# The subtract-and-multiply of the second layer norm, moved from VectorE to GpSimd

## Chip, cores, metric

The kernel runs on all 8 cores of one Trainium2 chip. Each core does 16 of the 128 graphs on its own; there is no traffic between cores. The metric is the device time in microseconds (us) of the slowest core, median over runs.

## What is computed

Four blocks follow each other on x (128 graphs, 128 nodes, 384 features, float32), each with a residual and a layer norm:

```python
x = _layernorm(x + _L0_gnn_ref(x, ..., adj))   # attention, 6 heads of 64
x = _layernorm(x + _L1_gnn_ref(x, adj, ...))   # graph attention, 12 heads of 32
x = _layernorm(x + _L2_gnn_ref(x, ..., adj))   # as L0
x = _layernorm(x + _L3_gnn_ref(x, adj, ...))   # as L1

def _layernorm(x, axis=-1, eps=1e-05):
    m = jnp.mean(x, axis=axis, keepdims=True)
    v = jnp.var(x, axis=axis, keepdims=True)
    return (x - m) / jnp.sqrt(v + eps)
```

A graph attention block ends with

```python
feat_out = jax.nn.elu(feat_out)
gate = jax.nn.sigmoid(feat_in @ H_w.T + H_b)
return gate * feat_out + (1.0 - gate) * feat_in
```

The change touches the layer norm behind it, that of L1 and L3.

## The kernel before, in words

A unit is one graph in one of two passes: units 0 to 15 do L0 and L1 for the core's 16 graphs, units 16 to 31 do L2 and L3 for the same graphs. One unit works on tiles of 128 nodes (partitions) by 384 features. Its result goes to DRAM (`mid` after the first pass, `out` after the second), and the second pass loads it again.

The work of a unit is cut into stages. Each of the five instruction queues (PE is TensorE, ACT is ScalarE, DVE is VectorE, POOL is GpSimd, SP issues the DMAs) runs the stages in an order that a table of the program gives word by word (`PE_STEPS`, `ACT_STEPS`, `DVE_STEPS`, `POOL_STEPS`, `SP_STEPS`): `gat_norm@14` is the stage gat_norm of unit 14. Six to eight units are under way at once. A queue works strictly in the order of its table; between engines, semaphores are waited for.

Stages that matter here, in the order in which a unit passes them:

- Attention: `scores` (PE, L662), `att_max` (DVE, L988, reads the scores S in PSUM), `att_exp` (ACT, L842), `att_reciprocal` (DVE, L995, writes rT), `att_divide` (POOL, L1158, two of 128x384, on pT), `probs_T`, `context`, `out_proj` (PE, L669, L683, L588 to L590), `att_sum` and statistics (DVE, L1005 to L1015), `att_rstd` (POOL, L1164 and L1166, writes rs), `att_norm` (DVE, L1021, writes y).
- Graph attention: `h_proj`, `gate_proj` (PE, L588 to L590), `h_tanh` (ACT, L875, writes th), `h_bias` (DVE, L1034, writes ha and so frees a PSUM bank), `src_dst_product` (POOL, L1174, 128x768, writes hw), `src_dst_terms` (DVE, L1050, reads hw), `src_dst_parts` (POOL, L1184 to L1190, four small ones that split the terms into three bfloat16 pieces), `src_dst` (PE, L725, reads the pieces), `src_dst_out` (DVE, L1060), a small DMA, `logits` (PE, L732), `leaky` (ACT, L880), `mask` (DVE, L1068), `gat_max` (DVE, L1077, writes mG), `gat_exp` (ACT, L891), `gat_probs_T`, `weighted_T` (PE, L742, L756), `weighted_T_out` (ACT, L906, writes oT), `o_back` (PE, L766), `gat_divide`, `elu`, `elu_less_y` (DVE, L1092, L1098, L1103; ACT, L915 between the first two).
- The gate and the second norm: `gate_weight`, `gate_product`, `gated_sum` (POOL, L1197, L1203, L1208, on `tail`), `gat_stats`, `gat_mean_var` (DVE, L1108, L1114), `gat_rstd` (POOL, L1212 adds eps to the variance, L1214 raises it to -1/2, both 128x1), `gat_norm` (DVE, L1119: `tail` minus the mean times the reciprocal deviation, 128x384 float32 in SBUF, in place), `store` (SP), which waits for the norm. `gat_mean_var` of a unit also waits for the norm of two units before, since mv2 and rs2 have two slots.

Two more stages turn up beside them: `x_T_low` (DVE, L971) and `weight_low` (DVE, L965), which subtract a rounded copy from the full value; in the first pass the first has both its inputs in SBUF, the second always has.

Of the kernel before, what the change touches and what calls it, by code (L numbers as in the profile page):

```python
# [219 lines left out]
src_dst_terms@4 att_stats@5 gat_stats@1 att_mean_var@5 gat_mean_var@1 gat_reciprocal@2 gate_bias@4 att_norm@5  # L220
src_dst_out@4 gat_norm@1 att_max0@7 att_max1@7 context_low@6 gat_divide@2 att_reciprocal@7 elu@2 y_T_low@5
elu_less_y@2 gat_reciprocal@3 mask0@4 gat_max0@4 gat_stats@2 mask1@4 gat_mean_var@2 gat_max1@4 v_bias@8 h_bias@5
x_T_low@12 gat_norm@2 att_sum@6 mask2@4 src_dst_terms@5 att_stats@6 gat_max2@4 att_max0@8 att_mean_var@6 att_max1@8
src_dst_out@5 gat_divide@3 att_norm@6 gate_bias@5 elu@3 elu_less_y@3 y_T_low@6 context_low@7 mask2@5 x_T_low@13
gat_max2@5 gat_stats@3 att_reciprocal@8 gat_mean_var@3 h_bias@6 v_bias@9 gat_reciprocal@4 att_sum@7 att_stats@7
mask1@5 gat_norm@3 gat_max1@5 gat_divide@4 mask0@5 src_dst_terms@6 gat_max0@5 elu@4 att_mean_var@7 elu_less_y@4
src_dst_out@6 gate_bias@6 att_norm@7 gat_stats@4 gat_mean_var@4 y_T_low@7 att_max0@9 gat_norm@4 context_low@8 mask1@6
att_max1@9 gat_max1@6 h_bias@7 mask2@6 att_reciprocal@9 gat_max2@6 x_T_low@14 src_dst_terms@7 mask0@6 att_sum@8
gat_max0@6 att_stats@8 v_bias@10 att_mean_var@8 src_dst_out@7 gat_reciprocal@5 att_norm@8 gate_bias@7 y_T_low@8
# [1037 lines left out]
```

## Time and profile before

| | |
|---|---|
| median of 3 runs | 581.01 us (580.78 to 582.14) |
| the profiled execution | 582.36 us; its slowest core (core 2) spans 580.5 us, the others 574.6 to 579.6 |
| mean granted TensorE clock, 8 cores | 0.978 to 0.987 |
| PE (TensorE matmuls) | busy 540.2 us, 93% of the span, 5185 instructions |
| DVE (VectorE) | busy 476.9 us, 82%, 1242 |
| ACT (ScalarE) | busy 477.5 us, 82%, 1741 |
| POOL (GpSimd) | busy 307.1 us, 53%, 486 |

The page of the profile is of the slowest core. A matmul's end is modelled and matmuls overlap, so 93% is not TensorE at its peak. The profile's view by slices has TensorE at nine tenths or ten from 75 us to 520 us; before it are the loads of weights, behind it the last units drain. From about 317 to 511 us the trace repeats itself every 32.35 us, two units at a time: six such periods. The chain that ended last runs over VectorE for 34% of the span, TensorE 23%, GpSimd 13%, ScalarE 8%.

### The profile page before, as it was taken

The page shows a single profiled execution, that of the slowest core. Times are in us where ns is not written, and L with a number is a line of the kernel's source. Part 1 is how long each engine was busy: PE and PEld are TensorE (multiplying, and loading weights), DVE is VectorE, ACT ScalarE, POOL GpSimd, SP SyncE. Part 2 cuts the span into 40 slices and gives each one's busy share as a digit, 9 for nine tenths or more (in the row PEclk, how much of TensorE's full clock was granted, in tenths as well). Part 3 has the DMA queues.
Part 4 walks back from the last instruction along what each step waited for, and adds up shares of the span by engine and source line. Part 5 has one row for each costly group of instructions (what it writes and reads, how often), then busy time and mean ns, then how long its engine had stood idle before and what let it go on. Part 6 is the DMA issues. An engine that isn't in the chain of part 4 may idle for free.

```text
span 580.5 us, 15935 instructions; the slowest of 8 cores (574.6 to 580.5 us)
## 1 busy us (share of the span) xinstructions
PE 540.2 (93%) x5185; PEld 487.7 (84%) x5185; DVE 476.9 (82%) x1242; ACT 477.5 (82%) x1741; POOL 307.1 (53%) x486
## 2 busy tenths in 40 slices
PE   8769999999989999989999999999999999999873
PEld 8768988898888898978898989899898989887652
DVE  1565578898988888997979899897989899899973
ACT  1364598998889899998989899898979899898792
POOL 0032455565654656765565736565564647457633
PEclk9788999999999999999999999999999999999978
DMA  7764110101100011100100000100100000000000
GB/s 218 206 220 158 32 39 18 44 29 56 29 29 16 29 31 40 60 29 1 45 15 29 30 29 17 43 15 30 29 16 30 31 29 29 16 16 16 16 30 28
DMA packets 15553, 26.46 MB, mean 46 GB/s; under 512 B 3056, under 2 KB 13552, under 8 KB 15472
## 3 DMA queue, kind: packets, MB, share of 16 engines
q1 hardware_dynamic: 15040, 23.68, 12.9%
q10 hardware_dynamic: 432, 1.77, 1.0%
q8 instruction: 43, 0.70, 0.5%
q14 instruction: 38, 0.31, 0.2%
HBM read 18.85 MB, written 6.29 MB: 43 GB/s over the span
## 4 chain that ended last, share of the span: by engine, by line
DVE 34%; PE 23%; issue 15%; POOL 13%; ACT 8%; DMA 5%; SPq 1%; DVEq 0%; POOLq 0%; ACTq 0%
DVE W L1068 4%; ACT L L891 4%; DVE S L988 3%; PE W L588 3%; POOL pT L1158 3%; PE W L590 3%; PE W L589 3%; DVE mG L1077 3%; DMA xT<-in_xT 2%; POOL tail L1203 2%; DMA ws<-in_L_gnn_Wf 2%; POOL tail L1208 2%; PE W L742 2%; DVE tail L1119 2%; PE W L756 2%
## 5 line engine op out<-in xcount | busy, mean ns | idle before, releaser
L891 ACT ACTIVATE L<-W,mG 128x128 f32<-128x128 f32 x384 | 139.6, 401 | 18.6 <-DVE mG L1077 18.0
L891 ACT ACTIVATION_READ_ACCUMULATOR L<-W,mG 128x1 f32 x384 | 92.5, 241 | 0.0
L1158 POOL TENSOR_TENSOR pT<-pT,rT 128x384 f32<-128x384 f32 x64 | 54.1, 865 | 49.0 <-DVE rT L995 49.0
L1068 DVE COPY_PREDICATED_SCALAR W<-nota,masked 128x512 f32 x96 | 70.7, 740 | 5.7 <-ACT W L880 5.7
L842 ACT ACTIVATE pT<-S,mT 128x128 f32<-128x128 f32 x192 | 68.7, 383 | 4.6 <-DVE mT L988 4.3
L1174 POOL TENSOR_TENSOR hw<-th,rows 128x768 f32<-128x768 f32 x32 | 58.8, 1837 | 19.1 <-ACT th L875 18.6
L1077 DVE TENSOR_REDUCE mG<-W 128x4 f32<-128x512 f32 x96 | 65.5, 683 | 1.0
L742 PE MATMUL W<-ident,L 128*128 128x128 f32 x384 | 59.1, 277 | 6.0 <-ACT L L891 4.4
L880 ACT ACTIVATE W<-W 128x512 f32<-128x512 f32 x96 | 59.4, 626 | 4.0 <-PE W L732 3.9
L899 ACT ACTIVATE ptG<-W 128x512 f32<-128x512 f32 x96 | 58.1, 628 | 2.4 <-PE W L742 2.3
L742 PEld LDWEIGHTS W<-ident,L 128*128 128x128 f32 x384 | 45.5, 142 | 14.8 <-issue 7.7
L1203 POOL TENSOR_TENSOR tail<-gate,tail 128x384 f32<-128x384 f32 x32 | 32.8, 1025 | 44.3 <-DVE tail L1103 44.2
L1153 POOL TENSOR_TENSOR x<-x,rows 128x384 f32<-128x384 f32 x32 | 32.3, 1014 | 37.8 <-DMA rows<-in_rows 27.3
L988 DVE CUSTOM_DVE_ANT_0 S<-S,nota 128x128 f32<-128x128 f32 x192 | 49.6, 318 | 1.8 <-PE S L662 1.5
L842 ACT ACTIVATION_READ_ACCUMULATOR pT<-S,mT 128x1 f32 x192 | 42.5, 221 | 0.0
L732 PE MATMUL W<-sel,sd 99*128 99x512 bf16 x96 | 34.8, 383 | 2.2 <-DVE ha L1034 1.6
L850 ACT ACTIVATE ptT<-S 128x384 f32<-128x384 f32 x64 | 32.4, 525 | 3.6 <-PE S L669 3.5
L662 PEld LDWEIGHTS S<-kT,qT 64*128 64x128 f32 x384 | 24.5, 191 | 11.7 <-issue 11.4
L662 PE MATMUL S<-kT,qT 64*128 64x128 f32 x384 | 30.7, 294 | 3.8 <-issue 3.8
L669 PE MATMUL S<-ident,pT 128*128 128x128 f32 x192 | 31.6, 278 | 2.3 <-POOL pT L1158 2.0
L1208 POOL TENSOR_TENSOR tail<-y,tail 128x384 f32<-128x384 f32 x32 | 32.7, 1021 | 1.3
L1108 DVE BATCH_NORM_STATS2 st<-tail 128x6 f32<-128x384 f32 x32 | 17.6, 551 | 18.3 <-POOL tail L1208 18.3
(164 smaller groups left out, 1910.9 us busy)
## 6 DMA issues: line engine op xcount, KB each, us to landing
x<-in_x SPq DMA_DIRECT2D x16, 192.0 KB, 2.4
mid<-tail SPq DMA_DIRECT2D x16, 192.0 KB, 1.9
x<-mid SPq DMA_DIRECT2D x16, 192.0 KB, 2.3
out<-tail SPq DMA_DIRECT2D x16, 192.0 KB, 1.9
xT<-in_xT SPq DMA_DIRECT2D x13, 192.0 KB, 2.4
ws<-in_L_gnn_Wf SPq DMA_DIRECT2D x2, 576.0 KB, 8.4
ws<-in_L_gnn_W SPq DMA_DIRECT2D x2, 576.0 KB, 8.4
ws<-in_L_gnn_H_w SPq DMA_DIRECT2D x2, 576.0 KB, 8.5
```

Source lines behind the costliest of these rows:

```text
L662: done = mm(S4[:, b, f, :], qT[64 * b:64 * b + 64, v // 2 % NQ, f, v % 2, :], kT[64 * b:64 * b + 64, v // 2 % NQ, f, v % 2, :], start=True ...
L742: done = tr(ps[:, i * 128:(i + 1) * 128], L[:, v % NL, GB * t + i, :], ident[:, :])
L842: done = av(pT[:, s, :], S4[:, b, s % 3, :], ACT.Exp, bias=mT[:, s:s + 1], scale=-1.0, accum_out=lT[:, s:s + 1])
L880: av(z_, z_, ACT.Prelu, alpha=0.2).then_inc(a_w[t], 1)
L891: done = av(L[:, v % NL, a, :], bank[f"logits{t}", v][:, i * 128:(i + 1) * 128], ACT.Exp, bias=mG[:, v % NG, a:a + 1], accum_out=lG[:, v % ...
L899: av(ptG[:, v % NPG, GB * t:GB * t + GB, :], four(bank[f"gat_probs_T{t}", v][:, :]), ACT.Copy).then_inc(a_ptG[t], 1)
L988: done = vec.tensor_tensor_reduce(s_, s_, nota[:, v % GRAPHS, :], FAR, 3.0e38, ALU.add, ALU.min, mT[:, s:s + 1])
L1068: vec.copy_predicated(four(bank[f"logits{t}", v][:, :]), nota[:, v % GRAPHS, :].unsqueeze(1).to_broadcast([128, GB, 128]), masked[:, :].un ...
L1077: vec.tensor_reduce(mG[:, v % NG, GB * t:GB * t + GB], four(bank[f"logits{t}", v][:, :]), AX.X, ALU.max, negate=True).then_inc(d_mG[t], 1)
L1158: g.tensor_tensor(p_, p_, bc(rT[:, 3 * b:3 * b + 3], 128), ALU.mult).then_inc(g_pn[b], 1)
L1174: g.tensor_tensor(hw[:, :, :], th[:, :].unsqueeze(1).to_broadcast([128, 2, D]), wsd[:, half(v), :].rearrange("p (s n) -> p s n", s=2), ALU ...
L1203: g.tensor_tensor(t_, gate[:, v % NGATE, :], t_, ALU.mult).then_inc(g_op, 1)
```

## The change

The stage gat_norm goes from VectorE's table to GpSimd's, where it stands directly behind gat_rstd of the same unit, for all 32 units. Its semaphore is named after the new engine; `store` and `gat_mean_var` wait for that one. All other stages stand in the order in which they stood, on all five queues.

```diff
@@ DVE_STEPS (pieces)
-v_bias@30 context_low@28 y_T_low@27 gat_divide@24 att_reciprocal@29 gat_norm@23 elu@24 elu_less_y@24 gat_stats@24
-gat_mean_var@24 mask2@26 gat_max2@26 gat_norm@24 h_bias@27 src_dst_terms@27 gat_reciprocal@25 mask0@26 gat_max0@26
...
@@ POOL_STEPS (a piece)
-gate_product@0 gated_sum@0 gat_rstd@0 att_divide1@5 att_divide0@5 src_dst_product@3 src_dst_parts@3 att_rstd@4
+gate_product@0 gated_sum@0 gat_rstd@0 gat_norm@0 att_divide1@5 att_divide0@5 src_dst_product@3 src_dst_parts@3
...
@@ SP
             def store(v):
-                sp.wait_ge(d_res, v + 1)
+                sp.wait_ge(g_res, v + 1)
...
@@ DVE
             def gat_mean_var(v):
                 dve.wait_ge(d_st2, v + 1)
                 if v > 1:
-                    dve.wait_ge(d_res, v - 1)
+                    dve.wait_ge(g_res, v - 1)
                 vec.bn_aggr(mv2[:, v % 2, :], st2[:, v % 2, :]).then_inc(d_mv2, 1)
-
-            def gat_norm(v):
-                dve.wait_ge(g_rs2, v + 1)
-                t_ = tail[:, v % NTAIL, :]
-                vec.tensor_scalar(t_, t_, mv2[:, v % 2, 0:1], rs2[:, v % 2, :], ALU.subtract, ALU.mult).then_inc(d_res, 1)
...
@@ POOL
+            def gat_norm(v):
+                pool.wait_ge(g_rs2, v + 1)
+                t_ = tail[:, v % NTAIL, :]
+                g.tensor_scalar(t_, t_, mv2[:, v % 2, 0:1], rs2[:, v % 2, :], ALU.subtract, ALU.mult).then_inc(g_res, 1)
```

The queues of PE, ACT and SP have the same instructions in the same order. In the pieces below st2, mv2, ve2 and rs2 are the statistics, mean and variance, variance plus eps, and reciprocal deviation of the second norm; the lines of VectorE's stages are the same in both kernels down to L1114, those of GpSimd's are 5 lower in the changed one.

**VectorE inside a period** (around the norm of unit 14; units 16, 18, 20, 22 and 24 look the same). Before:

```order
L1114 BN_AGGR mv2<-st2 128x2
L1068 COPY_PREDICATED W3<-nota,masked 128x512
L1077 TENSOR_REDUCE mG<-W3 128x4
L1119 TENSOR_SCALAR tail<-tail,mv2,rs2 128x384
L1034 TENSOR_TENSOR ha<-W2,rows 128x384
L1050 TENSOR_REDUCE terms<-hw 128x24
L1085 RECIPROCAL rG<-lG 128x12
```

Now:

```order
L1114 BN_AGGR mv2<-st2 128x2
L1068 COPY_PREDICATED W3<-nota,masked 128x512
L1077 TENSOR_REDUCE mG<-W3 128x4
L1034 TENSOR_TENSOR ha<-W2,rows 128x384
L1050 TENSOR_REDUCE terms<-hw 128x24
L1085 RECIPROCAL rG<-lG 128x12
```

The norm is gone; h_bias and the reduction of hw follow directly on gat_max.

**GpSimd at the same place.** Before:

```order
L1212 TENSOR_SCALAR ve2<-mv2 128x1
L1214 TENSOR_TENSOR rs2<-ve2,mhalf 128x1
L1174 TENSOR_TENSOR hw<-th,rows 128x768
L1184 CAST pieces<-terms 128x2x12
L1186 TENSOR_TENSOR rest<-terms,pieces 128x24
```

Now:

```order
L1207 TENSOR_SCALAR ve2<-mv2 128x1
L1209 TENSOR_TENSOR rs2<-ve2,mhalf 128x1
L1214 TENSOR_SCALAR tail<-tail,mv2,rs2 128x384
L1169 TENSOR_TENSOR hw<-th,rows 128x768
L1179 CAST pieces<-terms 128x2x12
```

The norm now stands ahead of the product hw, which VectorE's reduction waits for.

**GpSimd in unit 8**, before the periods set in (units 7, 9 and 12 have the same order here). Before:

```order
L1214 TENSOR_TENSOR rs2<-ve2,mhalf 128x1
L1184 CAST pieces<-terms 128x2x12
L1186 TENSOR_TENSOR rest<-terms,pieces 128x24
L1188 CAST pieces<-rest 128x2x12
L1190 TENSOR_TENSOR pieces<-rest,pieces 128x2x12
L1164 TENSOR_SCALAR ve<-mv 128x1
```

Now:

```order
L1209 TENSOR_TENSOR rs2<-ve2,mhalf 128x1
L1214 TENSOR_SCALAR tail<-tail,mv2,rs2 128x384
L1179 CAST pieces<-terms 128x2x12
L1181 TENSOR_TENSOR rest<-terms,pieces 128x24
L1183 CAST pieces<-rest 128x2x12
L1185 TENSOR_TENSOR pieces<-rest,pieces 128x2x12
L1159 TENSOR_SCALAR ve<-mv 128x1
```

The norm stands ahead of the four small instructions that make the pieces for TensorE.

## Rows read from the trace of the kernel before

**Rows 1.** Stretches: busy us (and count) of PE, PEld, DVE, ACT, POOL; clock; DMA.

```profile
100.00:315.00 215.00, 207.66 (x1971) 186.88 (x1970) 189.63 (x500) 192.96 (x715) 126.00 (x195) 1.00 0.10 33
...
414.13:446.48 32.35, 31.96 (x309) 29.13 (x309) 29.06 (x77) 28.92 (x109) 18.84 (x31) 1.00 0.08 26
```

**Rows 2.** Groups of instructions: busy us, mean ns, idle before, and its releaser.

```profile
L1119 DVE TENSOR_SCALAR tail<-tail,mv,rs 128x384 f32<-128x384 f32 x32 | 25.9, 809 | 2.2 <-POOL rs L1214 2.1
...
L1203 POOL TENSOR_TENSOR tail<-gate,tail 128x384 f32<-128x384 f32 x32 | 32.8, 1025 | 44.3 <-DVE tail L1103 44.2
...
L1214 POOL TENSOR_TENSOR rs<-ve,mhalf 128x1 f32<-128x1 f32 x32 | 18.2, 568 | 2.7
L1197 POOL TENSOR_SCALAR gate<-gate 128x384 f32<-128x384 f32 x32 | 17.4, 543 | 25.0 <-ACT gate L869 24.3
```

**Rows 3.** Timeline of VectorE in one period: start, duration, engine, line, operation.

```profile
432.28 0.69 DVE L1077 TENSOR_REDUCE mG<-W 128x4 f32<-128x512 f32 x1
432.88 1.71 DVE L1119 TENSOR_SCALAR tail<-tail,mv,rs 128x384 f32<-128x384 f32 x1
...
434.98 0.94 DVE L1050 TENSOR_REDUCE terms<-hw 128x24 f32<-128x768 f32 x1
...
436.25 0.76 DVE L1068 COPY_PREDICATED_SCALAR W<-nota,masked 128x512 f32 x1 [0.20 <-ACT W L880]
```

**Rows 4.** Timeline of GpSimd in the same period.

```profile
426.97 1.75 POOL L1158 TENSOR_TENSOR pT<-pT,rT 128x384 f32<-128x384 f32 x2 [1.67 <-DVE rT L995]
...
432.00 0.57 POOL L1214 TENSOR_TENSOR rs<-ve,mhalf 128x1 f32<-128x1 f32 x1
432.54 1.84 POOL L1174 TENSOR_TENSOR hw<-th,rows 128x768 f32<-128x768 f32 x1
...
436.86 0.24 POOL L1190 TENSOR_TENSOR pieces<-rest,pieces 128x24 bf16<-128x24 f32 x1
```

**Rows 5.** Timeline of TensorE in the same period.

```profile
435.21 0.38 PE L732 MATMUL W<-sel,sd 99*128 99x512 bf16 x1 [0.27 <-DVE ha L1034]
...
437.45 0.22 PE L725 MATMUL W<-identb,pieces 128*72 128x128 bf16 x1
...
440.37 0.49 PE L766 MATMUL W<-ident,oT 128*128 128x128 f32 x3
```

**Rows 6.** Timeline of ScalarE in the same period.

```profile
433.00 0.37 ACT L891 ACTIVATE L<-W,mG 128x128 f32<-128x128 f32 x1 [0.76 <-DVE mG L1077]
...
439.52 0.51 ACT L906 ACTIVATE oT<-W 128x384 f32<-128x384 f32 x1
```

**Rows 7.** Timeline of VectorE before the period sets in.

```profile
139.61 1.70 DVE L971 TENSOR_TENSOR xTl<-xT,xTh 128x384 fp32r<-128x384 f32 x1
...
156.90 1.87 DVE L1119 TENSOR_SCALAR tail<-tail,mv,rs 128x384 f32<-128x384 f32 x1
...
195.82 0.68 DVE L1021 TENSOR_SCALAR y<-W,mv,rs 128x384 f32<-128x384 f32 x1 [0.45 <-POOL rs L1166]
...
241.24 1.32 DVE L965 TENSOR_TENSOR w1l<-ws,w1h 128x1152 fp32r<-128x1152 f32 x1
```

**Rows 8.** Timeline of TensorE before the period sets in.

```profile
144.91 0.25 PE L725 MATMUL W<-identb,pieces 128*72 128x128 bf16 x1 [0.30 <-POOL pieces L1190]
...
162.58 0.25 PE L725 MATMUL W<-identb,pieces 128*72 128x128 bf16 x1 [1.70 <-POOL pieces L1190]
...
241.13 0.22 PE L725 MATMUL W<-identb,pieces 128*72 128x128 bf16 x1
...
259.17 0.25 PE L725 MATMUL W<-identb,pieces 128*72 128x128 bf16 x1 [1.11 <-POOL pieces L1190]
```

**Rows 9.** Timeline of GpSimd, one conversion of unit 9.

```profile
257.56 1.23 POOL L1188 CAST pieces<-rest 128x24 bf16<-128x24 f32 x1
```

**Rows 10.** Timeline of VectorE behind the periods, norm of unit 27.

```profile
538.92 1.97 DVE L1119 TENSOR_SCALAR tail<-tail,mv,rs 128x384 f32<-128x384 f32 x1
```

**Rows 11.** Timeline of TensorE behind it.

```profile
544.75 0.25 PE L725 MATMUL W<-identb,pieces 128*72 128x128 bf16 x1 [0.93 <-POOL pieces L1190]
```

More of the change, by code:

```diff
@@ L220 @@
[L220 to L229, printed above, removed]
@@ new lines @@
+src_dst_parts@4 att_rstd@5 gat_rstd@1 gat_norm@1 gate_weight@4 residual@9 att_divide1@7 att_divide0@7 gate_product@2
+gated_sum@2 gat_rstd@2 gat_norm@2 src_dst_product@5 src_dst_parts@5 residual@10 att_rstd@6 gate_weight@5
+gate_product@3 gated_sum@3 att_divide1@8 att_divide0@8 gat_rstd@3 gat_norm@3 src_dst_product@6 residual@11
+src_dst_parts@6 att_rstd@7 gate_product@4 gate_weight@6 gated_sum@4 gat_rstd@4 gat_norm@4 src_dst_product@7
+att_divide1@9 att_divide0@9 src_dst_parts@7 att_rstd@8 residual@12 gate_weight@7 gate_product@5 src_dst_product@8
@@ new lines @@
+gated_sum@5 src_dst_parts@8 att_divide1@10 att_divide0@10 gat_rstd@5 gat_norm@5 att_rstd@9 residual@13 gate_weight@8
+gate_product@6 src_dst_product@9 att_divide1@11 att_divide0@11 src_dst_parts@9 gated_sum@6 att_rstd@10 gat_rstd@6
+gat_norm@6 residual@14 gate_weight@9 gate_product@7 gated_sum@7 src_dst_product@10 att_divide1@12 att_divide0@12
+gat_rstd@7 gat_norm@7 src_dst_parts@10 att_rstd@11 residual@15 gate_weight@10 gate_product@8 src_dst_product@11
+gated_sum@8 att_divide1@13 att_divide0@13 gat_rstd@8 gat_norm@8 src_dst_parts@11 att_rstd@12 residual@16
@@ new lines @@
+gat_rstd@12 gat_norm@12 src_dst_parts@15 att_rstd@16 gate_weight@15 residual@20 gate_product@13 att_divide1@18
+att_divide0@18 src_dst_product@16 att_rstd@17 src_dst_parts@16 gated_sum@13 gate_weight@16 residual@21 gat_rstd@13
+gat_norm@13 att_divide1@19 att_divide0@19 gate_product@14 gated_sum@14 gat_rstd@14 gat_norm@14 src_dst_product@17
+src_dst_parts@17 att_rstd@18 gate_weight@17 residual@22 gate_product@15 att_divide1@20 att_divide0@20
+src_dst_product@18 att_rstd@19 src_dst_parts@18 gated_sum@15 gate_weight@18 residual@23 gat_rstd@15 gat_norm@15
@@ new lines @@
+gate_weight@22 residual@27 gat_rstd@19 gat_norm@19 att_divide1@25 att_divide0@25 gate_product@20 gated_sum@20
+gat_rstd@20 gat_norm@20 src_dst_product@23 src_dst_parts@23 att_rstd@24 gate_weight@23 residual@28 gate_product@21
+att_divide1@26 att_divide0@26 src_dst_product@24 att_rstd@25 src_dst_parts@24 gated_sum@21 gate_weight@24 residual@29
+gat_rstd@21 gat_norm@21 att_divide1@27 att_divide0@27 gate_product@22 gated_sum@22 gat_rstd@22 gat_norm@22
+src_dst_product@25 src_dst_parts@25 att_rstd@26 gate_weight@25 residual@30 gate_product@23 att_divide1@28
@@ L350 @@
+gate_weight@29 gated_sum@27 att_rstd@31 gat_rstd@27 gat_norm@27 src_dst_product@30 gate_weight@30 src_dst_parts@30
+src_dst_product@31 gate_product@28 src_dst_parts@31 gated_sum@28 gate_weight@31 gat_rstd@28 gat_norm@28
+gate_product@29 gated_sum@29 gat_rstd@29 gat_norm@29 gate_product@30 gated_sum@30 gat_rstd@30 gat_norm@30
+gate_product@31 gated_sum@31 gat_rstd@31 gat_norm@31
 """
```

200 lines of the change are left out of this document (94 added, 106 removed).

## The prediction

> **What bounds the kernel now.** I read the stretches first, then the groups by line, then the timelines of the engines side by side. Between 100 and 315 us TensorE is busy 207.66 of 215 us; in one of the six periods that follow, 31.96 of 32.35 us, while VectorE has 29.06, ScalarE 28.92 and GpSimd 18.84, and the granted clock is full (2.4 GHz) in both stretches [rows 1]. So TensorE is nearly without a gap, VectorE and ScalarE have about 3.3 us of slack a period, and GpSimd has most. Freed VectorE time can shorten a period by what TensorE still stands idle in it, 32.35 - 31.96 = 0.39 us, and no more.
>
> The norm that is moved costs VectorE 25.9 us in 32 instructions, 0.81 us in the mean [rows 2]. That mean hides two kinds. The norm of unit 20 took 1.71 us [rows 3]; it started at 432.88, while GpSimd ran the product hw from 432.54 to 434.38 [rows 4], and ended 0.2 us behind it. Nine of the 32 are long like this. The others take 0.47 us or less: leaving out nine long ones (six of 1.7, and 1.87, 1.97 [rows 7, 10] and one of about 1.2 us) leaves 25.9 - 15.3 = 10.6 us for 23, or 0.46 us each. [...] The page "SBUF — State Buffer" of the Trainium skill (Who interferes with whom) says that a VectorE instruction in a two-port mode and a GpSimd instruction take one shared pair of ports in turn, and that the second fully waits. By that rule, and by the rows, the wait goes away with the move.
>
> **What the change removes.** 32 instructions from VectorE, 25.9 us with what they waited for the ports, and 2.2 us in which VectorE stood idle for the power of GpSimd [rows 2].
>
> **What it adds.** 32 instructions on GpSimd, 128x384 with one tensor input. The trace has no such instruction with two per-partition scalars there. The nearest row is gate_weight, same shape, tensor input and two arithmetic steps, with constants: 0.543 us. The gate product, with two tensor inputs, takes 1.025 us [rows 2]. The range is 0.51 to 1.03 us; I take 0.53, because the scalar form is the same. Each norm also waits for the power just ahead of it; GpSimd's powers show 2.7 us of such idle time in 32, 0.08 us each [rows 2]. So everything behind a norm in GpSimd's queue is 0.6 us later, 19.5 us in all, on an engine with 13.5 us free in each period. That costs where the next instruction there had been waited for.
>
> The page "GPSIMD Engine Reference" of the Trainium skill (Key points) speaks against the change: VectorE is about twice as fast in elementwise work. From VectorE's 0.44 to 0.47 us that would be about 0.9 us on GpSimd (an estimate by that page), and the sum below would come to 584.4 us in place of 580.2 (the third rival, with 0.37 us more per norm). The gate_weight row speaks for the lower price.
>
> **Inside a period (six of them, 317 to 511 us).** Odd units: GpSimd stood idle 1.67 us ahead of att_divide, after the power (the first of [rows 4]); the 0.6 us fit in. VectorE's norm of the odd unit was followed by a wait for ScalarE, so its 0.44 us give nothing. Even units: the power ends at 432.57, the norm would run from 432.65 to 433.18, and hw from there to 435.02 in place of 434.38 [rows 4]. The reduction of hw on VectorE started at 434.98 [rows 3]; now it starts at about 435.07. VectorE reaches it 1.6 us earlier and waits: the idle time has moved, not gone. The 0.09 us are covered by the 0.20 us that VectorE waits for ScalarE at 436.25 [rows 3]. The pieces, done at 437.10 [rows 4], get to 437.2, before src_dst at 437.45 [rows 5].
>
> What comes earlier is ha: TensorE waited 0.27 us for it at 435.21 [rows 5]. But ScalarE's exponentials at 433.00 wait for gat_max, which stands ahead of the norm and doesn't move [rows 3, 6]; from there ScalarE works without a visible pause to oT, done at 440.03 [rows 6], which o_back on TensorE (440.37) waits for [rows 5]. Whatever TensorE wins at 435.21 it gives back by there. I take 0 for a period; the ends are 0 and -0.39, so 0 to -2.3 us for six.
>
> **Before the periods.** Here the stages stand in changing order, so I go by the places where TensorE waits.
> - Unit 2: x_T_low took 1.70 us behind hw [rows 7]. With the norm first, it is at the head of the queue for the ports when the norm ends and hw goes behind it. TensorE's wait of 0.30 us at 144.91 [rows 8] and a like one just behind it shrink. Between -1.2 and +0.3 (if hw gets in first); I take -0.75.
> - Unit 3: the norm took 1.87 us, again behind hw, and held up the mask, the terms and with them the pieces, for which TensorE stood 1.70 us at 162.58 [rows 7, 8]. VectorE gets back 1.8 us, hw is 0.6 us later: 1.2 of it arrives. -1.2.
> - Unit 5: att_rstd now stands behind the norm; VectorE already waited 0.45 us for it before y at 195.82 [rows 7]. +0.5 (0 to +0.6).
> - Units 7 and 12: the pieces stand behind the norm. +0.6 each at most; +0.5 together.
> - Unit 8: pieces ready for TensorE at 241.13 [rows 8]. They are 0.6 us later, and weight_low on VectorE, 1.32 us long from 241.24 [rows 7], comes 0.4 us earlier, so it can take the ports in the middle of them, as in unit 9, where one conversion of 0.20 us took 1.23 us [rows 9]. +0.3 to +1.5; I take +0.6, because TensorE's next waits absorb a part.
> - Unit 9: the pieces, for which TensorE waits 1.11 us at 259.17 [rows 8], start 0.6 us later and then behind the same weight_low. +0.75 (+0.5 to +1.3).
> - Units 1, 4, 10, 11: 0.4 us of VectorE each, TensorE dense. -0.4 together (0 to -1.6). Units 0 and 6: 0.
>
> Sum: -0.75 - 1.2 + 0.5 + 0.5 + 0.6 + 0.75 - 0.4 = 0.
>
> **Behind the periods.** Unit 25: -0.3. Unit 26: hw 0.6 us later, VectorE just not waiting; +0.1. Unit 27: a norm of 1.97 us [rows 10] ahead of the masks and the terms, and TensorE waits 0.93 us for the pieces at 544.75 [rows 11]; -0.9 (0 to -1.9). Units 28 and 29: the engines idle there; 0. Unit 30: its norm stands ahead of the last gate product, in the final chain; +0.3 (0 to +0.6). Unit 31 changes engine at the same place, 0. Sum -0.8.
>
> The store of each unit follows the norm as before, at most 0.7 us later and mostly earlier; its buffer has three slots, and no row shows a wait for one.
>
> **Sum.** 0 + 0 - 0.8 = -0.8 us. The profiled execution took 582.36 us (span 580.5 and 1.86 around it), 1.35 above the median 581.01 of the runs. Its time becomes 581.6, the median 580.2.
>
> **Rivals.**
> - *The freed time arrives* (25%). TensorE's gaps close: 2.3 in the periods, 0.75 + 1.2 + 0.4 before, 1.2 behind, and the later norms on GpSimd find slack: -5.85, or 575.2 us. For it: VectorE holds the largest share of the chain that ended last. Against it: TensorE's 0.39 us [rows 1].
> - *GpSimd's queue takes over* (14%). src_dst waits for the pieces at each place where a norm stands ahead of them or of att_rstd: 0.6 us in units 5, 7, 8, 9, 12, 26 and 30, 4.2 in all, and 0.9 more for the blocked conversion of unit 8; of the gains of 3.55 us (units 2, 3, 1 to 11, 25, 27) half comes. +3.3, or 584.3 us. It decides where TensorE's waits for pieces [rows 8] grow in sum.
> - *The norm is slow on GpSimd* (11%), 1.03 us in place of 0.53. In a period the terms then start 0.09 + 0.50 = 0.59 us late, the mask 0.39 late after its 0.20 of cover [rows 3], and with it ScalarE: 6 x 0.39 = 2.3; 0.5 more in five places before and two behind, 3.5. With -0.8: +5.0, or 586.0 us. At 0.9 us, as the "GPSIMD Engine Reference" of the Trainium skill would have it, the same working gives 6 x 0.26 + 7 x 0.37 - 0.8 = +3.4, or 584.4 us.
> - *It does nothing* is within the forecast (50%): 578.3 to 582.1.
>
> **From cases to chances.** A measurement tells some 0.3% (1.7 us) from no change: below 579.3 is faster, above 582.7 slower. The forecast's case: 0.14 faster, 0.34 same, 0.02 slower. First rival: 0.22 faster, 0.03 same. Second and third: 0.04 same, 0.21 slower. Together 0.36, 0.41, 0.23. The range is 576.0 to 584.0 us: it leaves out the far ends of the three rivals.
>
> **What would show it.** GpSimd's norms 0.51 to 0.56 us; the periods within 0.1 us of 32.35, the same idle time on VectorE now ahead of the reduction of hw, 1.6 us; TensorE's wait at src_dst of unit 3 down to some 0.5 us, that of units 8 and 9 up. I am wrong if a period changes by over 0.2 us (then TensorE or ScalarE was not what held it), if the norms take near 1 us, or if VectorE's late start of the terms passes on to src_dst.

## The result and the profile after

The changed kernel takes 603.91 us (median; 603.09 to 605.14) against 581.34 us (580.78 to 582.14) for the kernel before beside it: the ratio is 1.0389, 95% interval 1.0364 to 1.0414. It is slower by 22.6 us, where 580.2 us and a range of 576.0 to 584.0 had been forecast. Some executions are slow whatever the kernel, with a lower granted clock on part of the cores: the ratios leave these out, the medians given do not, and without them three would be a little lower, 574.81 us for e2_no_norm, 583.35 for e9_add_mult_later and 592.13 for e10_slow_odd.

The page's first part:

```profile
span 601.3 us, 15935 instructions; the slowest of 8 cores (595.8 to 601.3 us)
...
PE 545.5 (91%) x5185; PEld 492.6 (82%) x5185; DVE 455.7 (76%) x1210; ACT 478.9 (80%) x1741; POOL 358.0 (60%) x518
```

The stretches that answer to [rows 1], with the same columns: the one before the periods, and one period.

```profile
100.00:315.00 215.00, 200.89 (x1856) 180.95 (x1855) 173.25 (x456) 182.85 (x678) 139.82 (x199) 0.98 0.10 31
...
438.14:471.51 33.37, 32.11 (x311) 29.26 (x310) 27.10 (x76) 29.02 (x110) 22.05 (x33) 1.00 0.08 26
```

VectorE is 21.2 us lighter (455.7 against 476.9), GpSimd 50.9 us heavier (358.0 against 307.1). The period is 33.37 us in place of 32.35, and TensorE, whose busy time in it is nearly unchanged, stands idle 1.26 us of it in place of 0.39. The granted clock in the period is full in both kernels. The groups by line, in the columns of [rows 2], say what was added, and who waits:

```profile
L1214 POOL TENSOR_SCALAR tail<-tail,mv,rs 128x384 f32<-128x384 f32 x32 | 54.5, 1704 | 3.5
...
L1050 DVE TENSOR_REDUCE terms<-hw 128x24 f32<-128x768 f32 x32 | 30.3, 948 | 25.0 <-POOL hw L1169 24.8
...
L725 PE MATMUL W<-identb,pieces 128*72 128x128 bf16 x32 | 7.9, 248 | 22.1 <-POOL pieces L1185 21.9
```

One norm on GpSimd takes 1.70 us in the mean (1.66 to 1.68 but for one), not the 0.53 that the forecast took, and more than the 1.03 of its upper bound. TensorE's waits for the pieces went from 5.7 to 21.9 us. The timelines of one period, GpSimd first, which answers to [rows 4]:

```profile
438.14 1.67 POOL L1214 TENSOR_SCALAR tail<-tail,mv,rs 128x384 f32<-128x384 f32 x1
439.77 1.61 POOL L1153 TENSOR_TENSOR pT<-pT,rT 128x384 f32<-128x384 f32 x2
...
444.73 0.57 POOL L1209 TENSOR_TENSOR rs<-ve,mhalf 128x1 f32<-128x1 f32 x1
445.42 1.67 POOL L1214 TENSOR_SCALAR tail<-tail,mv,rs 128x384 f32<-128x384 f32 x1
447.05 1.83 POOL L1169 TENSOR_TENSOR hw<-th,rows 128x768 f32<-128x768 f32 x1
```

The timeline of all engines in the same period, of which these rows answer to [rows 3], [rows 5] and [rows 6]:

```profile
448.91 0.95 DVE L1050 TENSOR_REDUCE terms<-hw 128x24 f32<-128x768 f32 x1 [2.75 <-POOL hw L1169]
...
451.08 0.25 PE L725 MATMUL W<-identb,pieces 128*72 128x128 bf16 x1 [1.16 <-POOL pieces L1185]
...
451.36 0.37 ACT L891 ACTIVATE L<-W,mG 128x128 f32<-128x128 f32 x1 [0.92 <-DVE mG L1077]
```

From the start of the even unit's power to the start of the terms it was 434.98 - 432.00 = 2.98 us [rows 3, 4] and is 448.91 - 444.73 = 4.18: 1.20 us more. VectorE had 0.20 us of cover behind the terms [rows 3]; the period grew by 1.02. The odd unit's norm (438.14) ends as the next instruction, pT, becomes ready: it fills the 1.67 us of idle time that stood there [rows 4] and delays nothing.

Where the 20.8 us between the two spans lie, by the starts of hw (one per unit; they are the anchors of the timeline of GpSimd) on the slowest core of each. The runs named in the lower rows are told of below:

| us | ahead of hw of unit 0 | units 0 to 13 | 13 to 27 | 27 to 31 | behind | period |
|---|---|---|---|---|---|---|
| before | 63.4 | 207.3 | 226.6 | 50.0 | 33.2 | 32.35 |
| changed | 60.5 | 218.3 | 234.9 | 51.4 | 36.1 | 33.37 |
| e2_no_norm | 62.8 | 204.1 | 225.4 | 48.2 | 32.6 | 32.21 |
| e6_cheap | 61.7 | 208.2 | 226.5 | 48.0 | 33.4 | 32.23 |
| e13_cheap_nm2 | 62.5 | 209.2 | 227.7 | 48.2 | 33.7 | 32.43 |
| e14_later_load | 62.5 | 205.6 | 225.8 | 51.0 | 35.3 | 32.22 |
| e7_dve_behind_terms | 63.4 | 206.8 | 225.8 | 49.4 | 33.4 | 32.22 |
| e12_hybrid | 63.2 | 205.3 | 225.6 | 49.4 | 32.7 | 32.21 |

The loss is 11 us before unit 13, 8.3 in units 13 to 27 and 4.3 behind; 2.9 us less ahead of the first hw, where the kernels are alike and the slowest core is another one, make it 20.8.

A part of the loss outside the periods is TensorE's clock. In the kernel before, TensorE is granted its full clock on all 8 cores from 62 to 545 us, also where it waits (the two slices at eight tenths in the view by slices, 160 to 174 and 247 to 261 us, hold the waits of 1.70 and 1.11 us of [rows 8]). In the changed kernel it waits longer, and behind some of the waits the granted clock falls to half (1.2 GHz). The longest wait, on the slowest core:

```profile
265.87 0.32 PE L725 MATMUL W<-identb,pieces 128*72 128x128 bf16 x1 [2.93 <-POOL pieces L1185]
```

And two stretches of that core, one behind this wait and one behind a wait of 2.01 us, with the columns of [rows 1]; the granted clock is the third number from the end:

```profile
245.50:248.50 3.00, 3.00 (x25) 2.43 (x29) 1.12 (x5) 1.84 (x9) 0.65 (x2) 0.50 0.00 0
266.00:269.00 3.00, 3.00 (x25) 2.42 (x29) 1.73 (x6) 1.30 (x5) 1.10 (x3) 0.50 0.08 27
```

TensorE is busy all through them at half speed. The slowest core has three such stretches before unit 13 (from 197.5, 245.4 and 265.5 us) and one at 562.9, the other cores one or two before unit 13. Each lasts about 3.4 us and holds back 1.7 us of full-speed work, an estimate from the granted clock: 5.1 of the 11 us before unit 13, and up to 1.7 behind. The same core's TensorE is busy 204.3 us between hw of units 0 and 13, where it was 199.9 before.

### The profile page after: what moved, and what is told of

Its sections match the earlier page's. It is cut to its first block, busy times and chain, and to the rows that moved or that the text cites. A ratio compares the mean times of both kernels' runs of the same rounds, so it can differ in the third digit from the quotient of the medians.

```text
span 601.3 us, 15935 instructions; the slowest of 8 cores (595.8 to 601.3 us)
## 1 busy us (share of the span) xinstructions
PE 545.5 (91%) x5185; PEld 492.6 (82%) x5185; DVE 455.7 (76%) x1210; ACT 478.9 (80%) x1741; POOL 358.0 (60%) x518
## 4 chain that ended last, share of the span: by engine, by line
POOL 25%; DVE 25%; PE 24%; issue 14%; ACT 7%; DMA 3%; POOLq 0%; DVEq 0%; SPq 0%; ACTq 0%
POOL hw L1169 5%; POOL tail L1214 5%; POOL pT L1153 4%; ACT L L891 3%; DVE W L1068 3%; DVE S L988 3%; POOL rs L1209 2%; DVE terms L1050 2%; PE W L588 2%; PE W L590 2%; PE W L589 2%; DVE mG L1077 2%; PE W L756 2%; POOL tail L1198 2%; PE S L662 2%
## 5 line engine op out<-in xcount | busy, mean ns | idle before, releaser
L742 PE MATMUL W<-ident,L 128*128 128x128 f32 x384 | 60.4, 282 | 5.0 <-ACT L L891 4.0
L1214 POOL TENSOR_SCALAR tail<-tail,mv,rs 128x384 f32<-128x384 f32 x32 | 54.5, 1704 | 3.5
L1050 DVE TENSOR_REDUCE terms<-hw 128x24 f32<-128x768 f32 x32 | 30.3, 948 | 25.0 <-POOL hw L1169 24.8
L662 PE MATMUL S<-kT,qT 64*128 64x128 f32 x384 | 32.2, 303 | 4.8 <-issue 4.8
L662 PEld LDWEIGHTS S<-kT,qT 64*128 64x128 f32 x384 | 25.8, 200 | 12.7 <-issue 12.4
L1203 POOL TENSOR_TENSOR tail<-y,tail 128x384 f32<-128x384 f32 x32 | 32.6, 1020 | 1.3
## 6 DMA issues: line engine op xcount, KB each, us to landing
ws<-in_L_gnn_Wf SPq DMA_DIRECT2D x2, 576.0 KB, 9.0
ws<-in_L_gnn_W SPq DMA_DIRECT2D x2, 576.0 KB, 9.0
ws<-in_L_gnn_H_w SPq DMA_DIRECT2D x2, 576.0 KB, 9.4
```

Source lines behind the costliest of these rows:

```text
L662: done = mm(S4[:, b, f, :], qT[64 * b:64 * b + 64, v // 2 % NQ, f, v % 2, :], kT[64 * b:64 * b + 64, v // 2 % NQ, f, v % 2, :], start=True ...
L742: done = tr(ps[:, i * 128:(i + 1) * 128], L[:, v % NL, GB * t + i, :], ident[:, :])
L1214: g.tensor_scalar(t_, t_, mv2[:, v % 2, 0:1], rs2[:, v % 2, :], ALU.subtract, ALU.mult).then_inc(g_res, 1)
```

## The experiments

My theory after the result: the change did what its order says, and only the price of the norm's instruction was wrong; where it stands ahead of hw or the pieces, it is on the path to src_dst. The rivals: any instruction ahead of hw costs, whatever its length; GpSimd has no room for it anywhere; or the loss lies in the moved waits of store and gat_mean_var. The first four runs set these apart.

**e1_constants: the norm with constants.**

```diff
-g.tensor_scalar(t_, t_, mv2[...], rs2[...], ALU.subtract, ALU.mult)
+g.tensor_scalar(t_, t_, 0.0, 2.0, ALU.subtract, ALU.mult)
```

> The changed kernel with one edit: the norm on GpSimd subtracts 0.0 and multiplies by 2.0, constants, in place of the mean and the reciprocal deviation (so this kernel leaves out the second normalisation). Same place in the order, same semaphores. Theory 1, the price is what failed: this form takes 0.54 us as gate_weight does, against 1.67 us measured for the form with two per-partition scalars, and with it the forecast's own ledger holds: 580.2 us, period within 0.1 us of 32.35. Theory 2, proportional: each 0.1 us behind the power costs the same wherever it stands, so 0.6 of 1.75 us gives 0.6/1.75 of the 22.6 us measured, 7.7 us: 589 us, period 32.7. Theory 3, the queue itself: the place ahead of hw costs, whatever the length: over 595 us.

Measured: 600.23 us, ratio 1.033 (1.0308 to 1.0351). By the time alone, theory 3. But the premise had failed: with constants the instruction takes 1.52 us, not 0.54.

```profile
L1214 POOL TENSOR_SCALAR tail<-tail 128x384 f32<-128x384 f32 x32 | 49.8, 1555 | 2.8
```

So the run did not test the price of the forecast, and the cause of the long duration is not the per-partition scalars, as I had thought.

**e2_no_norm: the norm on neither engine.** Store and gat_mean_var wait for the power.

```diff
-gat_rstd@14 gat_norm@14 src_dst_product@17
+gat_rstd@14 src_dst_product@17
...
-sp.wait_ge(g_res, v + 1)
+sp.wait_ge(g_rs2, v + 1)
...
-dve.wait_ge(g_res, v - 1)
+dve.wait_ge(g_rs2, v - 1)
```

> The changed kernel without the norm on either engine (it leaves out subtract and multiply; store and gat_mean_var wait for the power instead). It shows what VectorE's 25.9 us were worth where GpSimd pays nothing. Forecast's ledger (periods bound by TensorE, norm off the path): 577 to 581 us, period 32.0 to 32.35. Rival, the freed time arrives: below 575 us. If the loss of 22.6 us lay in something else than GpSimd's instruction (a changed wait of store or gat_mean_var), this kernel would be slow as well, above 590 us.

Measured: 574.91 us, ratio 0.9894 (0.9876 to 0.9912). The loss is not in the moved waits. VectorE's 25.9 us are worth 6.2 us where GpSimd pays nothing, which is near the forecast's first rival (575.2). It lies just inside that rival's branch (below 575 us) and outside the ledger's 577 to 581 us. In a period they are worth 32.35 - 32.21 = 0.14 us.

**e3_forms: four forms in one kernel,** by unit number.

```diff
+op = (lambda: g.tensor_scalar(t_, t_, m_, r_, ALU.subtract, ALU.mult),
+      lambda: g.tensor_scalar(t_, t_, m_, None, ALU.subtract),
+      lambda: g.tensor_scalar(t_, t_, m_, 2.0, ALU.subtract, ALU.mult),
+      lambda: g.tensor_scalar(t_, t_, 0.0, 2.0, ALU.subtract, ALU.mult))[v % 4]
```

> The changed kernel with four forms of the norm on GpSimd, by unit number modulo 4: 0 both per-partition scalars (subtract, multiply); 1 one per-partition scalar, subtract alone; 2 one per-partition scalar and the constant 2.0; 3 constants alone (it leaves out parts of the second normalisation). If a per-partition scalar costs by operand: 1.67, about 1.1, about 1.1, 0.54 us. If any per-partition scalar takes a slow path: 1.67, 1.67, 1.67, 0.54. If what costs is two steps with scalars: 1.67, 0.54, 1.67, 0.54.

Measured (the instructions that touch `tail`, GpSimd; ns, minimum, median, maximum), with lines 1215 to 1218 in the order of the diff:

```profile
L1215 POOL TENSOR_SCALAR tail<-tail,mv,rs x8: 1658/1663/1667, 104.3 to 570.4; 128x384 f32<-128x384 f32 x8
L1216 POOL TENSOR_SCALAR tail<-tail,mv x8: 1263/1266/2414, 128.1 to 578.7; 128x384 f32<-128x384 f32 x8
L1217 POOL TENSOR_SCALAR tail<-tail,mv x8: 1587/1592/1594, 138.4 to 588.0; 128x384 f32<-128x384 f32 x8
L1218 POOL TENSOR_SCALAR tail<-tail x8: 1515/1519/1521, 156.0 to 593.5; 128x384 f32<-128x384 f32 x8
```

None of the three patterns: a per-partition scalar adds 0.07 us each, and the second step 0.33; 1.27 us are there with one step and one scalar. The kernel with these four took 599.32 us in one run.

**e4_norm_later: the slow norm, later in GpSimd's order.** In the periods:

```diff
-gated_sum@14 gat_rstd@14 gat_norm@14 src_dst_product@17 src_dst_parts@17 att_rstd@18
+gated_sum@14 gat_rstd@14 src_dst_product@17 src_dst_parts@17 gat_norm@14 att_rstd@18
@@ SP
-store@13 store@14 dst_rows@17
+store@13 dst_rows@17 store@14
```

> The changed kernel with the full norm (1.67 us) on GpSimd, but later in GpSimd's order: for units 14 to 24, even, behind the pieces of the unit three ahead in place of ahead of the product hw; for units 2 to 9 and 12 behind the attention's power or a residual; units 26, 27 and 30 likewise; the stores of these units stand behind the copies of the rows that they had stood ahead of on SP. Theory 1, what costs is the chain power, norm, hw, terms, pieces, src_dst: the periods come back to 32.4 to 32.8 us and the time to 583 to 590 us. Rival, GpSimd has no room for 1.7 us anywhere (it delays the next pT or the attention's power instead): period stays at 33.2 or more, time above 597 us.

Measured: 587.44 us, ratio 1.0113 (1.0094 to 1.0132), and periods of 32.23 us: at the full 1.67 us a norm in the right place costs a period nothing, so GpSimd has the room. But from hw of unit 14 to that of unit 16 it took 38.0 us, 5.3 more than e2_no_norm (32.7). TensorE stood there for a load (its timeline):

```profile
313.35 0.90 PE L610 MATMUL W<-ident,x 128*128 128x128 f32 x3 [3.20 <-DMA x<-mid]
```

My own edit had put the store of unit 12, and with it the load of x for unit 20 behind it on SP, later. Around and behind that wait the granted clock was half, from 312 to 318.6 us; the wait and the half clock together are about the 5.3 us.

**e5_forms8: eight more forms.**

```diff
+op = (lambda: g.tensor_scalar(t_, t_, 2.0, 0.5, ALU.mult, ALU.add),
+      lambda: g.tensor_scalar(t_, t_, r_, m_, ALU.mult, ALU.add),
+      lambda: g.tensor_scalar(t_, t_, 0.5, 2.0, ALU.add, ALU.mult),
+      lambda: g.tensor_scalar(t_, t_, 0.5, None, ALU.subtract),
+      lambda: g.tensor_scalar(t_, t_, r_, None, ALU.mult),
+      lambda: g.tensor_scalar(t_, t_, r_, m_, ALU.mult, ALU.subtract),
+      lambda: g.tensor_scalar(t_, t_, m_, None, ALU.add),
+      lambda: g.tensor_scalar(t_, t_, 2.0, None, ALU.mult))[v % 8]
```

> The changed kernel with eight forms of the norm's instruction on GpSimd, 128x384 each, by unit number modulo 8: 0 multiply by 2.0, add 0.5; 1 multiply by rs2, add mv2 (both per partition); 2 add 0.5, multiply by 2.0; 3 subtract 0.5 alone; 4 multiply by rs2 alone; 5 multiply by rs2, subtract mv2; 6 add mv2 alone; 7 multiply by 2.0 alone (it leaves out the second normalisation). The run before it showed 1.52 us for subtract and multiply with constants, while gate_weight with multiply and add of constants takes 0.54. Theory 1, multiply-then-add is a fast form whatever the scalars are: 0 and 1 take 0.54 us, 2 about 1.5. Theory 2, fast only with constants: 0 takes 0.54, 1 about 1.6. Theory 3, subtract is what is slow: 3 and 5 take 1.2 us or more, all others 0.6 or less. Theory 4, it is the tile and not the form (gate against tail): all about 1.3 to 1.7, also 0.

Measured (same view; lines in the order of the diff):

```profile
L1215 POOL TENSOR_SCALAR tail<-tail x4: 511/514/521, 105.8 to 505.0; 128x384 f32<-128x384 f32 x4
L1216 POOL TENSOR_SCALAR tail<-tail,rs,mv x4: 664/668/1806, 129.0 to 526.9; 128x384 f32<-128x384 f32 x4
L1217 POOL TENSOR_SCALAR tail<-tail x4: 512/512/517, 139.3 to 537.6; 128x384 f32<-128x384 f32 x4
L1218 POOL TENSOR_SCALAR tail<-tail x4: 1191/1192/1194, 156.2 to 546.4; 128x384 f32<-128x384 f32 x4
L1219 POOL TENSOR_SCALAR tail<-tail,rs x4: 1260/1263/1267, 166.7 to 562.3; 128x384 f32<-128x384 f32 x4
L1220 POOL TENSOR_SCALAR tail<-tail,rs,mv x4: 1668/1670/1675, 193.8 to 570.6; 128x384 f32<-128x384 f32 x4
L1221 POOL TENSOR_SCALAR tail<-tail,mv x4: 1264/1270/1272, 213.5 to 579.8; 128x384 f32<-128x384 f32 x4
L1222 POOL TENSOR_SCALAR tail<-tail x4: 1205/1206/1211, 225.3 to 584.9; 128x384 f32<-128x384 f32 x4
```

The pair of steps decides. Multiply with add, in either order, takes 0.51 us with constants and 0.67 with per-partition scalars. A single step, even a multiply by a constant, takes 1.2 us, more than twice as long as two steps of the quick pair, and a pair with a subtract 1.5 to 1.67. Nearest is theory 1, for 0 and 1, but none had form 2 quick and the single steps slow. The tile is not it.

**e6_cheap: the change at the forecast's price.** The norm's instruction becomes gate_weight's own form, in the same place.

```diff
+g.tensor_scalar(t_, t_, 0.25, 0.25, ALU.mult, ALU.add)
```

> The changed kernel with the norm on GpSimd replaced by gate_weight's own form, multiply by 0.25 and add 0.25, in the norm's place (it leaves out the second normalisation). If it takes 0.54 us there, this is the change at the price that the forecast had taken. Theory 1, only the price was wrong: 580.2 us, the forecast's own sum. Theory 2, the time goes in a straight line with the price (574.9 us at none, 600.2 at 1.52 us): 574.9 + 0.54/1.52 x 25.3 = 583.9 us. Theory 3, a step: the queue costs as soon as anything stands ahead of hw, over 590 us. If this instruction takes 1.3 us or more on this tile, the run says nothing between them, and the time is 595 us or more.

Measured: 579.89 us, ratio 0.998 (0.997 to 0.9991), the instruction 0.512 us (median). That is theory 1, within 0.3 us of the forecast's sum; the straight line's 583.9 falls, and so does the step. The period is 32.23 us. The time is not linear in the price: the first 0.51 us costs 5.0 us over e2_no_norm, the next 1.01 us (to e1_constants) 20.3. A part of that bend is the clock: in e2_no_norm no core has a stretch at half clock between 62 and 545 us, in e6_cheap three of the eight have one (the slowest at 258 us), in e1_constants the slowest has two there.

**e7_dve_behind_terms: the other way out, the norm kept on VectorE,** away from GpSimd's hw:

```diff
-mask2@16 gat_max2@16 gat_norm@14 h_bias@17 src_dst_terms@17 gat_reciprocal@15
+mask2@16 gat_max2@16 h_bias@17 src_dst_terms@17 gat_norm@14 gat_reciprocal@15
```

> The kernel before (norm on VectorE), with the norm moved behind the reduction of hw in units 3, 14, 16, 18, 20, 22 and 24, and behind gate_bias in unit 27, so that it no longer starts while GpSimd runs hw. The norms there should take 0.46 us in place of 1.7 to 1.97. If VectorE's wait for the ports is worth something: faster, 577 to 580 us. By the forecast's account of a period (TensorE bound, the wait only turns into a wait for hw): unit 3 and unit 27 alone give 1 to 2 us, 579 to 581.

Measured: 578.7 us, ratio 0.9961 (0.9948 to 0.9975), faster than both kernels. The norm of an even unit takes 0.47 us in place of 1.71 [rows 3], and VectorE then waits for hw instead:

```profile
433.41 0.95 DVE L1051 TENSOR_REDUCE terms<-hw 128x24 f32<-128x768 f32 x1 [0.98 <-POOL hw L1175]
434.28 0.47 DVE L1120 TENSOR_SCALAR tail<-tail,mv,rs 128x384 f32<-128x384 f32 x1
```

The norm of unit 27, which still starts (537.90) while GpSimd runs hw (537.42 to 539.24), still takes 1.56 us, where I had expected 0.46. The long norms before were a wait for GpSimd and not work; the rule of one shared port pair ("SBUF — State Buffer" of the Trainium skill, Who interferes with whom) fits this too.

**e8_add_mult: the same result from the quick pair.** VectorE writes the negated mean, GpSimd adds it and multiplies, in the changed kernel's place.

```diff
+vec.tensor_scalar(nm2[:, v % 2, :], mv2[:, v % 2, 0:1], -1.0, None, ALU.mult).then_inc(d_nm, 1)
...
-g.tensor_scalar(t_, t_, mv2[...], rs2[...], ALU.subtract, ALU.mult)
+g.tensor_scalar(t_, t_, nm2[...], rs2[...], ALU.add, ALU.mult)
```

> The changed kernel with the same result from the form that was quick on GpSimd: add the negated mean, multiply by the reciprocal deviation, both per partition (0.67 us for multiply and add with such scalars). VectorE writes the negated mean, 128x1, behind gat_mean_var. By the straight line between the runs at 0.51 us (579.9) and at 1.52 us (600.2): 579.9 + 0.16 x 20.1 = 583.1 us, a little slower than the kernel before. If only prices under some limit are hidden, as the forecast's ledger has it: 579.9 plus at most 32 x 0.16 x one third, 581.6 us. If add with per-partition scalars is slow, 1.6 us: over 595 us.

Measured: 584.66 us, ratio 1.006 (1.0042 to 1.0079). The norm takes 0.66 us; 19 of the 22.6 us are back by the change of form, with the negation added. It is 1.6 us over the straight line, and the period 32.42 us, 0.2 over e6_cheap.

**e9_add_mult_later: quick form and later places** (e8_add_mult with the orders of e4_norm_later).

```diff
-gat_rstd@14 gat_norm@14 src_dst_product@17 src_dst_parts@17
+gat_rstd@14 src_dst_product@17 src_dst_parts@17 gat_norm@14
```

> The same, and in the later places of the run e4_norm_later. With 1.67 us in these places the time was 587.4, with no norm 574.9: a straight line gives 574.9 + 0.67/1.67 x 12.5 = 579.9 us. If the later place hides the quick form in whole: 575 to 577 us, and then this beats both kernels and the one with VectorE's norm behind the terms (578.7). If the dst rows and stores moved on SP are what costs in e4_norm_later: 583 us or more.

Measured: 583.91 us, ratio 1.0038 (1.0025 to 1.0052), by the number the third branch. The period was 32.43 us again although the norm stood elsewhere, so the 0.2 us point at what both kernels have in common, the negation (e13_cheap_nm2 tests it). And TensorE waited for the load of unit 20 here too (2.64 us at 313.21, with half clock behind it to 316.6).

**e10_slow_odd and e11_slow_even: the slow form in one half of the units.**

```diff
+if v % 2 == 1:      # e11_slow_even: == 0
+    g.tensor_scalar(t_, t_, mv2[...], rs2[...], ALU.subtract, ALU.mult)
+else:
+    g.tensor_scalar(t_, t_, nm2[...], rs2[...], ALU.add, ALU.mult)
```

> As e8_add_mult, but odd units keep the slow form (subtract, multiply, 1.67 us), even units have the quick one. In a period GpSimd stood idle 1.67 us ahead of the attention's division, behind the odd unit's power, and 1.67 - 0.67 = 1.0 us more would fit in: period within 0.15 us of that of e8_add_mult, and what is added (at most 10 places outside the periods) 0 to 6 us. Rival, GpSimd's length alone counts: half of the 600 - 583 = 17 to 20 us, 9 to 10 us more, and the period 0.5 longer.

> As e8_add_mult, but even units keep the slow form (1.67 us, ahead of hw in the periods), odd units have the quick one. If the chain power, norm, hw, terms, mask, ScalarE is what costs: the period is 0.8 to 1.0 us longer than that of e8_add_mult (33.2 to 33.4), and with the places outside 10 to 18 us more. Rival, GpSimd's length alone counts: 9 to 10 us more, period 0.5 longer. The two halves should add up to the whole: 603.9 less e8_add_mult.

Measured: 592.31 us (ratio 1.018, 1.0159 to 1.0201) and 596.56 us (1.0258, 1.0238 to 1.0279). Over e8_add_mult that is 7.7 and 11.9 us, together 19.6, where the whole is 603.9 - 584.7 = 19.2: the halves add up. The periods:

```profile
407.77:440.18 32.41, 32.33 (x310) 29.29 (x309) 27.51 (x77) 28.81 (x109) 21.01 (x34) 1.00 0.09 27
```

```profile
410.04:443.41 33.37, 32.33 (x310) 29.40 (x309) 27.41 (x76) 28.97 (x110) 21.13 (x33) 1.00 0.08 26
```

The slow odd norm (first) leaves the period where it was, the slow even one (second) makes it all of 0.95 us longer, with the same work on GpSimd (21.0 and 21.1 us). The place decides in a period, not the load on the engine. The 7.7 us of the odd units lie outside the periods, more than the 0 to 6 expected. The slowest core has three stretches at half clock there (from 197.5, 265.5 and 552.5 us), that of e8_add_mult one (258.5): some 3.4 of the 7.7 us by the same estimate as above.

**e13_cheap_nm2: e6_cheap with the negation.**

> e6_cheap with VectorE's negation of the mean (128x1) added as in e8_add_mult, not used by the norm, though it waits for it (it leaves out the second normalisation). The period was 32.23 us in e6_cheap and 32.42 in e8_add_mult, which differ in the negation and in 0.67 against 0.51 us of norm. If the negation on VectorE's path is what costs: period 32.4 us and 582 to 584 us. If the 0.16 us on GpSimd are what costs: period 32.23 us, time 580 to 581 us.

Measured: 584.0 us, ratio 1.0041 (1.0029 to 1.0053), period 32.43. So 4.1 of the 4.8 us between e6_cheap and e8_add_mult (3.5 by their ratios to the kernel before) are the negation, an instruction of 0.154 us that first waits for the aggregation's result, and 0.7 the longer norm. Only 1.2 us of it lie in the six periods. VectorE's rows there:

```profile
432.86 0.18 DVE L1116 BATCH_NORM_AGGREGATE mv<-st 128x2 f32<-128x6 f32 x1
433.08 0.15 DVE L1118 TENSOR_SCALAR nm<-mv 128x1 f32<-128x1 f32 x1
433.15 0.75 DVE L1070 COPY_PREDICATED_SCALAR W<-nota,masked 128x512 f32 x1
```

And in e6_cheap:

```profile
430.15 0.18 DVE L1114 BATCH_NORM_AGGREGATE mv<-st 128x2 f32<-128x6 f32 x1
430.25 0.72 DVE L1068 COPY_PREDICATED_SCALAR W<-nota,masked 128x512 f32 x1
```

The mask starts 0.29 us behind the start of the aggregation in place of 0.10; these 0.19 us match the period's 0.20.

**e14_later_load: e4_norm_later without its own defect.**

```diff
-dst_rows@15 store@12 load_x@20 load_x@21
+dst_rows@15 load_x@20 store@12 load_x@21
```

> e4_norm_later (the full slow norm, 1.67 us, in later places) with one more edit on SP: the load of x for unit 20 stands ahead of the store of unit 12. In e4_norm_later TensorE stood 2.6 us for that load, and units 14 to 16 took 5 us longer than without a norm. If that was the moved store and not GpSimd's time: 583 to 585 us, so that the place alone accounts for some 20 of the 22.8 us. If GpSimd's queue is what made it late: 586 to 588 us as before.

Measured: 582.29 us, ratio 1.0018 (1.0008 to 1.0029), even below what I expected. TensorE's wait for that load and the half clock behind it are gone. Against the kernel before, the full 1.67 us on GpSimd cost 0.2% in these places, and 3.9% directly behind the power; against e2_no_norm they still cost 7 us. Its GpSimd in one period:

```profile
429.50 1.84 POOL L1170 TENSOR_TENSOR hw<-th,rows 128x768 f32<-128x768 f32 x1
432.39 0.20 POOL L1180 CAST pieces<-terms 128x24 bf16<-128x24 f32 x1 [1.06 <-DVE terms L1051]
...
433.48 1.66 POOL L1215 TENSOR_SCALAR tail<-tail,mv,rs 128x384 f32<-128x384 f32 x1
437.36 0.23 POOL L1160 TENSOR_SCALAR ve<-mv 128x1 f32<-128x1 f32 x1 [2.22 <-DVE mv L1016]
```

Behind the norm GpSimd is still idle for 2.22 us.

**e12_hybrid: a version from both findings.** Units 0 to 12 as in e9_add_mult_later with the mended load, units 13 to 31 as in e7_dve_behind_terms.

```diff
+ONGP = 13
...
+sp.wait_ge(g_res, v + 1) if v < ONGP else sp.wait_ge(d_res, v + 1 - ONGP)
...
+dve.wait_ge(g_res, v - 1) if v - 2 < ONGP else dve.wait_ge(d_res, v - 1 - ONGP)
```

> Both findings together, as a version of the kernel: units 0 to 12 have the norm on GpSimd in the quick form (add the negated mean, multiply) and in the later places, units 13 to 31 on VectorE, behind the reduction of hw where it had stood ahead of it; the load of x for unit 20 stands ahead of the store of unit 12. From the traces, first product hw to that of unit 13: 205.7 us with the quick form in later places (206.8 with VectorE's, 207.3 before); from there to the last product: 275.2 us as in e7_dve_behind_terms. So about 1.1 us under e7_dve_behind_terms: 577.6 us. If the quick form's gain before unit 13 is given back in units 13 to 16: 578.7 us or more.

Measured: 578.41 us, ratio 0.995 (0.9938 to 0.9962). The segments came near what was expected (205.3 us up to unit 13 for 205.7, 275.0 from there for 275.2), but the intervals of e12_hybrid and e7_dve_behind_terms overlap: no gain over the simpler one can be told. Both are faster than the kernel before by 0.4 to 0.5%.

## Why the prediction was wrong

- **The step that failed** is "What it adds": "The range is 0.51 to 1.03 us; I take 0.53, because the scalar form is the same." The instruction takes 1.67 us. gate_weight and the norm look alike in the trace (same operation, shape and tile kind), but gate_weight multiplies and adds, the norm subtracts and multiplies, and by e3_forms and e5_forms8 this pair of steps is worth 1.0 us, the per-partition scalars 0.15. Bounding by the nearest rows failed as well: both ends came from instructions of another form. Nothing in the trace bounded a subtract in this instruction, but two rows of the kernel before warned that one form of tensor_scalar does not price another. They are a single add on GpSimd, of 128x32 and of 128x1 (ns, minimum, median, maximum):

```profile
L1143 POOL TENSOR_SCALAR rows<-rows x2: 311/312/313, 31.7 to 32.0; 128x32 f32<-128x32 f32 x2
L1212 POOL TENSOR_SCALAR ve<-mv x32: 215/223/242, 104.7 to 576.7; 128x1 f32<-128x1 f32 x32
```

  A straight line through them gives 1.3 us at 384 elements (an estimate; e5_forms8 measured 1.19), more than twice gate_weight's two steps and above the upper bound of 1.03. The estimate by the "GPSIMD Engine Reference" of the Trainium skill (Key points; twice VectorE's time, 0.9 us) was nearer but fell short too: 1.67 is 3.6 times VectorE's 0.46.
- **The rest of the sum stands at the price that was taken.** e6_cheap: 579.89 us against 580.2. TensorE's wait at src_dst of unit 6, called unit 3's after the norm that stands ahead of its mask, fell from 1.70 to 0.40 us, that of unit 2's place (144.91) vanished with the one of 0.47 just behind it, that behind unit 9's norm rose from 1.11 to 1.76, and unit 8's became 1.14. The terms were -1.2, -0.75, +0.75 and +0.6: the last is off by a factor of two. Behind the periods -0.45 of the -0.9 came at the wait of [rows 11]. By the table, units 0 to 13 took 0.9 us more, where 0 was forecast, with one stretch at half clock among them, which the forecast had not reckoned with; from hw of unit 27 on it was 1.8 less, where 0.8 was forecast. So the agreement to 0.3 us is in part luck.
- **Inside a period** I took 0, with ends 0 and -0.39; e6_cheap has -0.12, e2_no_norm -0.14. Put the measured price into the same working: the norm ends at 432.65 + 1.67 = 434.32, hw at 436.16, the terms start at 436.2 in place of 434.98, 1.2 us late, less 0.20 of cover: +1.0 us. Measured: +1.02. And the forecast's "the 0.6 us fit in" for odd units holds even at 1.67 (e10_slow_odd, period unchanged).
- **"VectorE and ScalarE have about 3.3 us of slack a period"** is true of the sum and misled about the place: e13_cheap_nm2 puts 0.154 us between gat_mean_var and the mask, and the period grows by 0.2 and the kernel by 4.1 us. A mean over a period says nothing of the stretch that the next gat_max and ScalarE wait for.
- **The rivals.** The third had the mechanism (late terms, late mask, late ScalarE) with too low a price. Its own working at 1.67 us gives 6 x 1.03 for the periods, 7 x 1.14 for seven places, and -0.8: +13.4, or 594.4 us, still 9.5 short. The periods are right by it; what is short is the seven places outside them. In the changed kernel TensorE waits over 1 us for pieces at eight src_dst outside the periods, before at three, and the odd half alone costs 7.7 us there (e10_slow_odd). I counted places where a wait already stood; at 1.67 us places join in that had cover for 0.6, and behind the longer waits the clock falls to half, a term the forecast did not have (some 5 to 7 us on the slowest core, an estimate). The first rival is right about the gain and about nothing else: without a norm anywhere the time is 574.9, so GpSimd's cost at the price forecast is 5.0 us, and the 0 of the sum was the balance of the two.
- **The order was the second cause, and a handle of about the same size.** With the slow form in other places the time is 582.3 (e14_later_load), with the quick form in these places 584.7 (e8_add_mult), or 579.9 without the negation (e6_cheap). It takes both, the price and the place: each alone costs under 1%. What stays open is how the 14.7 us outside the periods (20.8 less 6 x 1.02) divide over single units, and how much of them the clock took: no run holds the waits and changes the clock alone. The halves by odd and even units are as far as the runs go.

## What to carry to other kernels

A duration may be taken from a row of another instruction only if its operations agree too, not just its name, shape and count of inputs; where they don't, measure that one instruction in the kernel before moving it, and let the upper bound say that it is unbounded. Put moved work behind what other engines wait for: 1.67 us was nearly free behind the pieces and cost a full microsecond a period ahead of the product. When an order on one queue is changed, look at what the transfers that follow it on the DMA queue feed. And when a change adds waits to TensorE, read the granted clock behind them: here the waits were followed by stretches at half clock, which came on top of their own length.
